# One-hot matrices of the summing passes built on ScalarE (Abs, Relu) in place of VectorE (is_equal)

## The edit

In the three summing passes VectorE no longer builds the one-hot matrices; it only adds. ScalarE takes the distance |offset - iota| of each of a quad's four tiles with one Abs each (the edge's offset as the bias) into a new buffer `s_dist` of two slots, then writes `s_mat` with one Relu(1 - distance) over the quad. The Abs of a quad may run as soon as its `s_dist` slot is free; the Relu waits for the `s_mat` slot, as the comparison did. The GAT passes keep the comparison on VectorE.

```diff
--- before.py
+++ after.py
@@ -593,6 +593,8 @@
 
 
         s_mat = sb("s_mat", [P, 2, QT, P])
+        s_dist = sb("s_dist", [P, 2, QT, P])
+        s_dist_ready = sem("s_dist_ready")
         idx_in = [sem(f"idx_in{k}") for k in range(BATCHES)]
         rows_in = [sem(f"rows_in{k}") for k in range(BATCHES)]
         multiplied = sem("multiplied")
@@ -636,6 +638,21 @@
             return nc.vector.tensor_tensor(s_mat[:, slot, :, :], iota[:, :].unsqueeze(1).to_broadcast([P, QT, P]),
                                            dst_rel[:, bass.ds(g * QT, QT)].unsqueeze(2).to_broadcast([P, QT, P]),
                                            ALU.is_equal)
+
+        def build_s_act(act, n, g, slot, d):
+
+            act.wait_ge(s_ready, n * NQ + g - 1)
+            for k in range(QT):
+                last = nc.scalar.activation(s_dist[:, slot, k, :], iota[:, :], ACT.Abs, scale=-1.0,
+                                            bias=dst_rel[:, bass.ds(g * QT + k, 1)])
+            last.then_inc(s_dist_ready, 1)
+            settle(act)
+            act.wait_ge(s_dist_ready, d * NQ + g + 1)
+            settle(act)
+            act.wait_ge(multiplied, n * NQ + SLOT_QUADS - 1 + g)
+            nc.scalar.activation(s_mat[:, slot, :, :].rearrange("p t c -> p (t c)"),
+                                 s_dist[:, slot, :, :].rearrange("p t c -> p (t c)"), ACT.Relu, bias=1.0,
+                                 scale=-1.0).then_inc(s_ready, 1)
 
         def windows(g):
 
@@ -684,14 +701,17 @@
                 @block.vector
                 def _(dve):
                     with dve.Fori(0, ROUNDS) as q:
-                        for j in range(-1, SLOT_QUADS):
-                            if j + 1 < SLOT_QUADS:
-                                build_s(dve, n, q * SLOT_QUADS + j + 1, (j + 1) % 2).then_inc(s_ready, 1)
-                            if j >= 0:
-                                def add(k, first):
-                                    at = acc[:, bass.ds(first, P)]
-                                    return nc.vector.tensor_tensor(at, at, ps[:, j % 2, k * P:(k + 1) * P], ALU.add)
-                                add_quad(dve, n, q * SLOT_QUADS + j, add)
+                        for j in range(SLOT_QUADS):
+                            def add(k, first):
+                                at = acc[:, bass.ds(first, P)]
+                                return nc.vector.tensor_tensor(at, at, ps[:, j % 2, k * P:(k + 1) * P], ALU.add)
+                            add_quad(dve, n, q * SLOT_QUADS + j, add)
+
+                @block.scalar
+                def _(act):
+                    with act.Fori(0, ROUNDS) as q:
+                        for j in range(SLOT_QUADS):
+                            build_s_act(act, n, q * SLOT_QUADS + j, j % 2, n - 1)
 
         def gat_pass(n, g, table, width, C, own_head):
```

## What the kernel has to compute

```python
xt = jnp.einsum('nd,rde->rne', x, W)          # one transformed copy of the nodes per relation
msg = xt[rel, src]                            # a row per edge
agg = jax.ops.segment_sum(msg, dst, num_segments=x.shape[0])
return jax.nn.relu(agg + x @ SW + b)          # the RGCN layer, run twice
...
m_data = Xs @ W_data.T + b_data               # typed layer, Xs = X[src]
m_ctrl = Xs @ W_control.T + b_control
msg = jnp.where((edge_types == 0)[:, None], m_data, m_ctrl)
agg = jax.ops.segment_sum(msg, dst, num_segments=X.shape[0])
```

## The kernel as it stood

| | |
|---|---|
| median of 3 runs | 6132.06 us (6127.47 to 6136.0) |
| span of the profiled execution | 6125.8 us |
| TensorE busy, matmuls | 2884.1 us (47%) |
| VectorE busy | 2884.3 us (47%) |
| ScalarE busy | 806.2 us (13%) |
| GpSimd busy | 4153.3 us (68%) |
| mean DMA traffic | 54 GB/s |

### Profiler output for the unedited kernel

How to read it: one execution, slowest core, us unless ns; L and a number is a source line. 1 busy time by engine, 2 the same in 40 slices (tenths; PEclk the granted TensorE clock), 3 DMA queues, 4 the chain that set the end, 5 groups by cost and what they waited for, 6 DMA issues and landing times. The chain is left out here.

```text
span 6125.8 us, 75709 instructions
## 1 busy us (share of the span) xinstructions
PE 2884.1 (47%) x15390; PEld 2348.7 (38%) x15391; DVE 2884.3 (47%) x9271; ACT 806.2 (13%) x1888; POOL 4153.3 (68%) x4170
## 2 busy tenths in 40 slices
PE   4566666674333333733333335333333545545456
PEld 2444444443333333433333334333333434444445
DVE  4676767763333333333333334333333445656556
ACT  3222222131000000300000002000000222222220
POOL 3777777605777777177777772777777477777772
PEclk7787777786565666855566557655566656665665
DMA  3222222222222222422222222222222111111111
GB/s 90 54 52 54 53 53 53 46 116 95 52 51 52 52 51 52 180 53 51 52 52 51 52 51 61 52 54 52 52 52 52 41 29 29 29 29 28 29 28 32
DMA packets 267823, 331.85 MB, mean 54 GB/s; under 512 B 156267, under 2 KB 186091, under 8 KB 267563
## 3 DMA queue, kind: packets, MB, share of 16 engines
q0 software_dynamic: 133120, 249.04, 17.9%
q1 hardware_dynamic: 134458, 80.64, 4.3%
HBM read 259.44 MB, written 67.79 MB: 53 GB/s over the span
## 5 line engine op out<-in xcount | busy, mean ns | idle before, releaser
L617 POOL DMA_INDIRECT rows<-tab_rel,idx_slot x1664 | 1620.7, 974 | 845.7 <-issue 839.0
L617 POOL DMA_INDIRECT rows<-tab_gat,idx_slot x1664 | 1717.0, 1032 | 663.5 <-issue 640.3
L680 PE MATMUL ps<-s_mat,rows 128*128 128x128 f32 x4992 | 1149.0, 423 | 2084.8 <-DMA rows<-tab_rel,idx_slot 1391.1
L680 PEld LDWEIGHTS ps<-s_mat,rows 128*128 128x128 f32 x4992 | 1070.7, 326 | 2162.8 <-issue 2162.8
L693 DVE TENSOR_TENSOR acc<-acc,ps 128x128 f32 x2496 | 721.1, 289 | 2069.9 <-PE ps L680 1790.6
L617 POOL DMA_INDIRECT rows<-tab_typ,idx_slot x832 | 807.5, 971 | 355.5 <-issue 351.8
L1035 PE MATMUL ps<-s_mat,g_weighted 128*128 128x128 f32 x3328 | 684.2, 369 | 171.8 <-DVE s_mat L636 171.2
L636 DVE TENSOR_TENSOR s_mat<-iota,dst_rel 128x512 f32<-128x512 f32 x1040 | 710.1, 686 | 64.3 <-issue 43.1
L1035 PEld LDWEIGHTS ps<-s_mat,g_weighted 128*128 128x128 f32 x3328 | 589.5, 266 | 244.0 <-issue 208.0
L1008 DVE TENSOR_TENSOR acc<-acc,ps 128x128 f32 x1664 | 476.8, 287 | 123.2 <-PE ps L1039 22.5
L953 ACT ACTIVATE g_dist<-ps,neg_p 128x512 f32<-128x512 f32 x416 | 285.9, 687 | 1526.0 <-PE ps L898 1502.0
(11 more groups left out here) (154 smaller groups left out, 2370.9 us busy)
## 6 DMA issues: line engine op xcount, KB each, us to landing
tab_rel<-p_stage SPq DMA_DIRECT2D x100, 512.0 KB
rows<-tab_gat,idx_slot POOLq DMA_INDIRECT x1664
rows<-tab_rel,idx_slot POOLq DMA_INDIRECT x1664
rows<-tab_typ,idx_slot POOLq DMA_INDIRECT x832
tab_typ<-p_stage SPq DMA_DIRECT2D x50, 128.0 KB
g_dtm_i<-in_dst_row SPq DMA_DIRECT2D x52, 65.0 KB, 2.3
idx_slot<-idx_src SPq DMA_DIRECT2D x208, 4.0 KB, 1.7
idx_slot<-idx_rel SPq DMA_DIRECT2D x208, 4.0 KB, 1.7
```

The costliest lines, as they stand in the source:

```text
L617: nc.gpsimd.indirect_dma_start(out=rows[:, j, 0:width], out_offset=None, in_=table[:, :], in_offset=bass.IndirectOffsetOnAxis(ap=idx_slot[ ...
L680: last = nc.tensor.matmul(ps[:, j % 2, k * P:(k + 1) * P], rows[:, j * QT + k, 0:D], s_mat[:, j % 2, k, :], start=True, stop=True)
```

## Measured

Run time went down by 1.3%.

The changed kernel takes 6049.42 us (6044.65 to 6052.79) against 6132.68 us of the kernel before (medians of four runs each), a ratio of 0.9867 with a 95% interval of 0.9854 to 0.9879. The span of its profiled execution is 6045.6 us, 80.2 us less than before.

What follows compares the result with a forecast made beforehand. The prediction took GpSimd, issuing the indirect gathers, to bound the summing passes. It took 30 ns off each of 2,496 gathers and added nothing for ScalarE: 6132 - 75 = 6057 us, range 6036 to 6105 us.

Steps and rivals of the forecast that it cites:

- The step: Summing passes: with the builds off VectorE, gathers fall from a mean of 974 to 944 ns, saving 75 us.
- The feared case: Summing passes: ScalarE's five operations hold up gathers, the 75 us become 375, time 6432 us; slower given 0.06.

## Afterwards

### Why the prediction was right

The main cause is a conflict between VectorE and GpSimd. In the kernel before, a gather that began more than 0.04 us into a VectorE comparison with both inputs in SBUF (the memory of the kernel's tiles) could not go ahead until the comparison was nearly done. In the three summing passes 177 of the 2,496 gathers were held up so, and together they took 73.1 us more than the undisturbed 944 ns each; the others took nothing more. Putting the comparison back on VectorE beside ScalarE's build, with its result unused, brought the kernel back to 6127 us, a ratio of 1.0002 (0.9992 to 1.0011) to the kernel before. Leaving the build on VectorE, with the iota read from PSUM (the memory that holds TensorE's products), gave 6048 us, as fast as the change.

**What bounds the summing passes.** The forecast said that GpSimd's gathers are the path and that VectorE's 0.69 us comparisons are hidden beside it. That held: each pass is as long as its 832 gathers plus an idle time of 253.2 to 253.3 us in both traces. VectorE lost 379 us of busy time and the span only 80. Whoever had priced the change by VectorE's comparison time (624 x 0.69 = 431 us) would have been out by a factor of five.

**What the change removes.** The step was read from one pair in the timeline: a gather that began 0.06 us into a comparison took 1.44 us, one that began under adds 0.94. Adds read PSUM and one SBUF tile, comparisons two SBUF tiles. Sorting all gathers bears out that gathers lengthen only under comparisons, though not under all of them: of the 229 that began while one ran, 36 began in its first 0.04 us and weren't held up, and 16 came too near its end. The forecast put the cause in both inputs and the output being in SBUF; the output plays no part, as the run with the iota in PSUM shows: comparisons of the same 684 ns that still write to SBUF, 244 gathers begun under one, none over 961 ns. The Trainium skill's "SBUF — State Buffer", section "Who interferes with whom", states that a VectorE instruction with two SBUF inputs contends with a GpSimd instruction that reads SBUF, and that one with at most one SBUF input, outside the 2-port perf modes, does not. The traces agree in both halves: 73.1 us over the usual time in the 229 gathers that began under comparisons with two SBUF inputs, and -0.1 us in the 244 that began under comparisons with one.

**The size.** The forecast took the mean down to the median, 974 - 944 = 30 ns, times 2,496 gathers, 75 us. The three passes lost 25.3 + 25.3 + 22.4 = 73.0 us. The 30 ns are an average of about 0.41 us in one gather of fourteen, and nothing in the others. The mean was enough to price the step, since all of the excess had one cause.

**What it adds.** The forecast gave ScalarE at most 3.4 us a quad against some 5 us and added nothing. ScalarE needed less, about 1.26 us for four Abs and 0.63 us for the Relu, and then waited for TensorE to free a slot. The feared case, in which ScalarE's operations hold up gathers too, didn't come: with five of them per quad the longest gather was 961 ns.

**What is left.** The forecast of 6057 us stands 8 us above the measured 6049.42. The spans of the two profiled executions differ by 80.2 us: 73.0 from the summing passes, and 7.6 from the gathers of the two GAT passes (863.0 + 853.9 us before, 860.3 + 849.0 after), less 0.4 elsewhere. The change doesn't touch the GAT passes, and over the five traces of this study, all with the same GAT code, these two sums range from 854.5 to 863.5 and from 847.2 to 853.9 us. So the 7.6 us lie within what those passes differ by from trace to trace, and are not put down to the change.

The change also leaves something behind. In the GAT passes the comparison is still on VectorE, and in the trace after their gathers take 138.4 us over 944 ns each: 57.6 us in 201 gathers that began under a comparison, and 32.5 us in 89 that began under the multiplication that weights the rows, which has two SBUF inputs as well. GpSimd's idle time between gathers in each of these passes is the same 253.2 to 253.3 us. Whether a cure there would shorten the kernel as much was not tried.

### What to carry to other kernels

When GpSimd issues the DMAs that set the pace, look at the spread of their durations, not only the mean: a median at the minimum with a long tail says that something holds up some of them, and the timeline says what was running when the long ones began. Here it was VectorE operations with two SBUF inputs. Moving them to ScalarE cured it at the cost of 1,122 us more busy time there; reading one input from PSUM cured it for one small copy per pass, and cutting the operation into quarters nearly did in one run (6058 us), since the wait is mostly the remainder of one operation. It isn't always: see the last example below.

### What the runs showed of the hardware

The conflict holds up whichever of the two comes second, but not for equally long. A gather that begins under a comparison with two SBUF inputs ends late by what the comparison has left, less 0.12 us: up to 0.52 us in the summing passes before. A comparison that meets the very start of a gather is held up too, but briefly: 58 of the 624 took 700 to 759 ns instead of 684, and each of them began between 0.04 us before and 0.02 us after a gather did. A comparison that began 0.04 us or more into a gather wasn't slowed: 405 of them took 683 to 693 ns. Nor does it slow the gather: gathers that began with no comparison running and then had one start under them have a mean of 943 and a maximum of 953 ns. With the iota in PSUM both effects are gone, and no comparison took over 693 ns. The timeline of the kernel before has a pair of either kind:

```profile
2719.88 0.94 POOL L617 DMA_INDIRECT rows<-tab_rel,idx_slot  x1 [0.30 <-issue]
2719.92 0.69 DVE L636 TENSOR_TENSOR s_mat<-iota,dst_rel 128x512 f32<-128x512 f32 x1
...
3138.76 0.76 DVE L636 TENSOR_TENSOR s_mat<-iota,dst_rel 128x512 f32<-128x512 f32 x1
3138.80 0.94 POOL L617 DMA_INDIRECT rows<-tab_rel,idx_slot  x1 [0.30 <-issue]
```

In the first the comparison starts 0.04 us after the gather and both run at their usual length. In the second the gather starts 0.03 us into the comparison, keeps its 0.94 us and lengthens the comparison to 0.76 us; with 0.06 us in place of 0.03 (the pair at 2739.78 and 2739.84 us of the same trace) the gather took 1.44 us and the comparison its usual 0.69. "SBUF — State Buffer" of the Trainium skill, section "SBUF: two separate sides", has whichever of the two starts first hold the shared ports for its whole instruction while the other blocks. For the comparison as the first that comes near what these traces show, less the 0.12 us; for the gather as the first it doesn't, as a comparison waits for it 0.075 us at most (759 - 684 ns) and not 0.94, and the measurement decides. What of the gather has to wait (reading its 128 indices from SBUF would be one candidate) was not tried.

A gather can also wait through several operations that follow each other closely. In the GAT passes, which the change doesn't touch, the longest gathers take over twice their usual time. One from the trace after:

```profile
225.08 2.38 POOL L619 DMA_INDIRECT rows<-tab_gat,idx_slot  x1 [0.30 <-issue]
...
225.19 0.25 DVE L890 COPY g_come_row<-g_coming 1x128 f32<-1x128 f32 x1
225.37 0.67 DVE L1005 TENSOR_TENSOR g_weighted<-rows,g_e_e 128x512 f32<-128x512 f32 x1
...
225.97 0.67 DVE L638 TENSOR_TENSOR s_mat<-iota,dst_rel 128x512 f32<-128x512 f32 x1
```

The gather ends at 227.46, 0.82 us after the end of the comparison at 226.64. That is the usual 0.94 us less 0.12, just as behind a single comparison, so this one fits a wait through the multiplication and the comparison both. Why it didn't go ahead between them is open, as it is for the one gather that did the same when the comparison was cut in four.
